# A two-layer transformer block on one core: order of the feed-forward work, and the grouping of the value product

## What was changed

The transposed probabilities of two query tiles now lie side by side for each tile of keys. The value product takes query tiles 2m and 2m + 1 together: one matmul of 256 columns for each head and tile of keys, and one of 128 for the last tile of keys, which only the second query tile needs. The keys of a product are divided over two steps, 2m + 3 and 2m + 4. The sixth projection of the next pair moves from step 3 to step 2, and the transpose of the inverses and its copy from step 2 to step 3. The scores of step 4 wait for that copy in every pair that has one before it. ScalarE takes y one step later, and takes the transposed hidden tile ahead of the exponentials of step 7. On VectorE the feed-forward work of a step comes ahead of the copy of the transposes, the projection copies and the inversion. The update of x stays last.

```diff
--- before.py
+++ after.py
@@ -187,7 +187,7 @@
         k_pair = carve3(2, T)
         v_pair = carve3(2, TB, 2 * AD)
         probs = carve3(4, T)
-        probsT = carve3(4, T)
+        probsT = carve3(4, TB, 2, P)
         yT = carve3(AP, T)
         neg_max = carve3(2 * TB)
         denom = carve3(2, 2 * TB)
@@ -510,6 +510,7 @@
 
         COPIES_BEFORE = [sum(1 + k // GT for k in range(i)) for i in range(TB + 1)]
         COPIES = COPIES_BEFORE[TB]
+        GROUPS = TB // 2
 
         def turned(n, i, hh, q):
 
@@ -523,10 +524,12 @@
             for q in range(1 + i // GT):
                 w = min(GW, (i + 1) * P - q * GW)
                 eng.wait_ge(a["pT"], turned(n, i, hh, q))
-                if q == 0:
-
-                    eng.wait_ge(a["pv"], ONE + TB * n + i - 1 + (i == 0 and not prev))
-                to, frm = probsT[:, 2 * (i % 2) + hh, q * GW:q * GW + w], bank(turn_bank(i, hh, q))[:, 0:w]
+                if q == 0 and (i >= 2 or prev):
+
+                    eng.wait_ge(a["pv"], ONE + GROUPS * n + i // 2 - 1)
+                keys = slice(GT * q, GT * q + w // P)
+                to = probsT[:, 2 * (i // 2 % 2) + hh, keys, i % 2, :]
+                frm = bank(turn_bank(i, hh, q))[:, 0:w].rearrange("p (k t) -> p k t", t=P)
                 if hh == 0:
                     eng.activation(to, frm, ACT.Copy).then_inc(a["t0_sb"], 1)
                 else:
@@ -537,7 +540,7 @@
         TAKEN_BY_SCALAR = (0, 2, 4)
 
 
-        AHEAD = {0: (0, 1), 1: (2, 3), 2: (4,), 3: (5,)}
+        AHEAD = {0: (0, 1), 1: (2, 3), 2: (4, 5)}
         AHEAD_BANKS = (1, 3)
 
         def take_projection(eng, n, parity, m, frm):
@@ -947,7 +950,7 @@
 
                 def take_y(n, p, half):
 
-                    act.wait_ge(a["pv"], ONE + TB * n + GT * half + GT)
+                    act.wait_ge(a["pv"], ONE + GROUPS * n + GROUPS // 2 * (half + 1))
                     apart(act)
                     act.activation(yT[:, ds(p, 1), half * GW:(half + 1) * GW].rearrange("p o t -> p (o t)"), bank(6),
                                    ACT.Copy).then_inc(a["y"], 1)
@@ -958,21 +961,23 @@
                             take_turned(act, n, step - 1, 0, prev)
                         elif prev:
                             take_turned(act, n - 1, TB - 1, 0, True)
+                        if tile is not None and not first and step == 7:
+                            take_hidden_tile(TB * (b - 1) + tile)
                         for hh in range(2):
                             u = 2 * step + hh
                             act.wait_ge(a["max"], ONE + 2 * TB * n + u + 1)
                             row = probs[:, 2 * (step % 2) + hh, 0:(step + 1) * P]
                             act.activation(row, row, ACT.Exp, bias=neg_max[:, u:u + 1], scale=-1.0,
                                            accum_out=denom[:, parity, u:u + 1]).then_inc(a["exp"], 1)
-                        if prev and step == 1:
+                        if prev and step == 2:
                             take_y(n - 1, p - 1, 1)
                         if next_turn is not None:
                             for m in AHEAD.get(step, ()):
                                 if m in TAKEN_BY_SCALAR:
                                     take_projection(act, n + 1, 1 - parity, m, AHEAD_BANKS[m % 2])
-                        if prev and step == 2:
+                        if prev and step == 3:
                             take_inverses(n - 1, AHEAD_BANKS[1])
-                        if step == GT + 1:
+                        if step == GT + 2:
                             take_y(n, p, 0)
                         if tile is not None and not first:
                             m = TB * (b - 1) + tile
@@ -980,8 +985,6 @@
                                 take_rows_tile(m)
                             if step == 1:
                                 tanh_tile(m)
-                            if step == 7:
-                                take_hidden_tile(m)
                     if next_turn is None:
                         take_turned(act, n, TB - 1, 0, True)
                         if next_b is not None:
@@ -1330,8 +1333,6 @@
                         pe.wait_ge(a[name + "_sb"], ONE + 2 * n + g + 1)
                     else:
                         pe.wait_ge(a["max"], ONE + 2 * TB * (n - 1))
-                    if m == 5:
-                        pe.wait_ge(a["inv_sb"], ONE + n - 1)
                     project(n, turn, parity, m, AHEAD_BANKS[m % 2])
 
                 def turn_inverses(n, to):
@@ -1355,7 +1356,7 @@
                         if i == GT and hh == 0:
                             if next_turn is not None:
                                 pe.wait_ge(a["v_sb"], ONE + 2 * n + 4)
-                            else:
+                            if prev:
                                 pe.wait_ge(a["inv_sb"], ONE + n)
                         for at in range(0, (i + 1) * P, GW):
                             w = min(GW, (i + 1) * P - at)
@@ -1363,22 +1364,27 @@
                                              start=True, stop=True)
                         last.then_inc(a["s"], 1)
 
-                def values_of(n, parity, i):
-
-                    if i == 0:
-
-                        pe.wait_ge(a["v_sb"], ONE + 2 * n + 2)
-                        pe.wait_ge(a["y"], ONE + 2 * n)
-                    if i == GT:
-                        pe.wait_ge(a["y"], ONE + 2 * n + 1)
-                    pe.wait_ge(a["t0_sb"], ONE + COPIES * n + COPIES_BEFORE[i + 1])
-                    pe.wait_ge(a["t1_sb"], ONE + COPIES * n + COPIES_BEFORE[i + 1])
-                    for kk in range(i + 1):
+                def values_of(n, parity, m, half):
+
+                    last_key = 2 * m + 1
+                    if half == 0:
+                        if m == 0:
+
+                            pe.wait_ge(a["v_sb"], ONE + 2 * n + 2)
+                            pe.wait_ge(a["y"], ONE + 2 * n)
+                        if m == GROUPS // 2:
+                            pe.wait_ge(a["y"], ONE + 2 * n + 1)
+                        pe.wait_ge(a["t0_sb"], ONE + COPIES * n + COPIES_BEFORE[2 * m + 2])
+                        pe.wait_ge(a["t1_sb"], ONE + COPIES * n + COPIES_BEFORE[2 * m + 2])
+                    for kk in range(half * (m + 1), (half + 1) * (m + 1)):
+                        first_query = 1 if kk == last_key else 0
+                        cols = slice((2 * m % GT + first_query) * P, (2 * m % GT + 2) * P)
                         for hh in range(2):
-                            last = pe.matmul(bank(6)[hh * AD:(hh + 1) * AD, i % GT * P:(i % GT + 1) * P],
-                                             v_pair[:, parity, kk, hh * AD:(hh + 1) * AD], probsT[:, 2 * (i % 2) + hh, kk * P:(kk + 1) * P],
-                                             start=(kk == 0), stop=(kk == i), skip_group_check=True)
-                    last.then_inc(a["pv"], 1)
+                            last = pe.matmul(bank(6)[hh * AD:(hh + 1) * AD, cols], v_pair[:, parity, kk, hh * AD:(hh + 1) * AD],
+                                             probsT[:, 2 * (m % 2) + hh, kk, first_query:2, :].rearrange("p a t -> p (a t)"),
+                                             start=(kk == 0), stop=(kk == last_key), skip_group_check=True)
+                    if half:
+                        last.then_inc(a["pv"], 1)
 
                 def turn_probs(n, i, hh, prev):
 
@@ -1404,24 +1410,24 @@
                 def pair(n, p, parity, prev, next_turn, tile):
                     for step in range(TB):
                         scores_of(n, parity, step, prev, next_turn)
+                        if prev and step == 3:
+                            if next_turn is not None:
+                                pe.wait_ge(a["v_sb"], ONE + 2 * n + 4)
+                            turn_inverses(n - 1, AHEAD_BANKS[1])
                         if step == 0 and prev:
                             turn_probs(n - 1, TB - 1, 0, True)
-                            values_of(n - 1, 1 - parity, TB - 2)
+                            values_of(n - 1, 1 - parity, GROUPS - 2, 1)
                             turn_probs(n - 1, TB - 1, 1, True)
                         elif step:
                             turn_probs(n, step - 1, 0, prev)
-                            if step >= 2:
-                                values_of(n, parity, step - 2)
+                            if step >= 3:
+                                values_of(n, parity, (step - 3) // 2, (step - 3) % 2)
                             elif prev:
-                                values_of(n - 1, 1 - parity, TB - 1)
+                                values_of(n - 1, 1 - parity, GROUPS - 1, step - 1)
                             turn_probs(n, step - 1, 1, prev)
                         if next_turn is not None:
                             for m in AHEAD.get(step, ()):
                                 project_next(n + 1, AP // 2 * b + next_turn, 1 - parity, m)
```

(35 more changed lines are left out.)

## The computation

```python
# second layer, attention (causal)
q = einsum('qdh,bcd->bhcq', Q, h); k = einsum('qdh,bcd->bhcq', K, h); v = einsum('vdh,bcd->bhcv', V, h)
att = einsum('bhcq,bhCq->bhcC', q, k) / d_query
att = where(causal, att, -inf)
p = softmax(att, axis=-1)
y = einsum('bhcC,bhCv->bhcv', p, v)
z = einsum('dvh,bhcv->bcd', W, y) * scale
x = x + ga * z
# second layer, feed-forward: blocks of 16 are quantised to a grid of 4 bits
gate = fp4_linear(h, w_gate); up = fp4_linear(h, w_up)
x = x + gb * fp4_linear(silu(gate) * up, w_down)
```

## The kernel as it stood

| | before |
|---|---|
| time, median of 3 runs | 2172.62 us (2169.3 to 2179.96) |
| the profiled execution: time | 2183.07 us |
| the profiled execution: span | 2181.2 us |
| TensorE matmul busy | 1882.2 us (86%) |
| TensorE weight load busy | 1123.1 us (51%) |
| VectorE busy | 1296.0 us (59%) |
| ScalarE busy | 1066.4 us (49%) |
| share of TensorE in the chain that ended last | 64% |
| share of the value product (line 1378) in that chain | 11% |

### Its profile

How to read it: one execution, slowest core, us unless ns; L and a number is a source line. 1 busy time by engine, 2 the same in 40 slices (tenths; PEclk the granted TensorE clock), 3 DMA queues, 4 the chain that set the end, 5 groups by cost and what they waited for, 6 DMA issues and landing times.

```text
span 2181.2 us, 42154 instructions
## 1 busy us (share of the span) xinstructions
PE 1882.2 (86%) x13185; PEld 1123.1 (51%) x13185; DVE 1296.0 (59%) x3135; ACT 1066.4 (49%) x2212; POOL 279.3 (13%) x283
## 2 busy tenths in 40 slices
PE   6888631999998899999999999999999899999954
PEld 3555421222222256666766666756666666666643
DVE  5767795223333355555566676557667656676756
ACT  2333111766776455565455555345555535555511
POOL 3444432000000000000200000020000020000120
PEclk8999855988998899999999999999999999999987
DMA  3000089788787001011000100101001000100100
GB/s 105 1 0 0 20 122 156 89 94 92 87 97 80 17 15 28 14 27 28 15 15 15 27 14 14 25 15 28 14 14 27 15 24 15 28 13 13 28 20 10
DMA packets 78107, 79.66 MB, mean 37 GB/s; under 512 B 4901, under 2 KB 58662, under 8 KB 77847
## 3 DMA queue, kind: packets, MB, share of 16 engines
q1 hardware_dynamic: 77975, 78.08, 22.9%
HBM read 70.06 MB, written 7.60 MB: 36 GB/s over the span
## 4 chain that ended last, share of the span: by engine, by line
PE 64%; issue 13%; DVE 8%; DMA 7%; ACT 4%; POOL 2%; SPq 1%; DVEq 1%; ACTq 0%; POOLq 0%; PEldq 0%
PE banks L1362 14%; PE banks L1400 13%; PE banks L1378 11%; PE banks L1319 5%; DMA arena<-wT_dram 4%; PE banks L1239 3%; PE banks L1230 3%; PE banks L1322 3%; PE banks L1514 2%; ACT arena L965 2%; DMA parts_dram<-arena 1%; ACT arena L926 1%; PE banks L1262 1%; DVE arena L553 1%; PE banks L1484 1%
## 5 line engine op out<-in xcount | busy, mean ns | idle before, releaser
L1772 DVE CUSTOM_DVE_ANT_0 arena<-banks,mod_rows 128x640 f32<-128x640 f32 (+7 forms) x512 | 369.5, 755 | 209.5 <-PE banks L1362 166.5
L965 ACT ACTIVATE arena<-arena 128x640 f32<-128x640 f32 (+7 forms) x512 | 392.8, 770 | 91.1 <-DVE arena L1772 88.3
L1362 PE MATMUL banks<-arena 64*128 64x512 f32 (+3 forms) x1536 | 344.0, 519 | 41.5 <-DVE arena L553 24.3
L1400 PE MATMUL banks<-const,arena 128*128 128x128 f32 x2304 | 363.7, 285 | 2.0 <-DVE arena L533 0.8
L531 ACT ACTIVATE arena<-banks 128x512 f32<-128x512 f32 (+3 forms) x384 | 174.6, 489 | 367.8 <-PE banks L1400 365.6
L1400 PEld LDWEIGHTS banks<-const,arena 128*128 128x128 f32 x2304 | 246.0, 141 | 158.9 <-issue 141.8
L1378 PE MATMUL banks<-arena 128*64 128x128 f32 x4608 | 308.1, 278 | 2.6 <-DVE arena L533 2.0
L926 ACT ACTIVATE arena<-banks 128x1024 f32<-128x1024 f32 x256 | 247.0, 1023 | 87.4 <-PE banks L1230 85.3
L533 DVE COPY arena<-banks 128x512 f32<-128x512 f32 (+3 forms) x384 | 202.0, 554 | 115.0 <-PE banks L1400 112.1
L1378 PEld LDWEIGHTS banks<-arena 128*64 128x64 f32 x4608 | 246.6, 136 | 44.5 <-issue 41.9
L1362 PEld LDWEIGHTS banks<-arena 64*128 64x128 f32 x1536 | 153.0, 187 | 179.1 <-issue 131.2
(11 more groups left out here) (189 smaller groups left out, 2006.4 us busy)
## 6 DMA issues: line engine op xcount, KB each, us to landing
arena<-wT_dram SPq DMA_DIRECT2D x64, 512.0 KB, 22.5
mod_rows<-inv_dram SPq DMA_DIRECT2D x64, 256.0 KB, 4.1
arena<-in_qkv SPq DMA_DIRECT2D x34, 192.0 KB, 3.9
arena<-parts_dram SPq DMA_DIRECT2D x48, 128.0 KB, 5.6
parts_dram<-arena SPq DMA_DIRECT2D x8, 384.0 KB, 8.5
x<-in_x SPq DMA_DIRECT2D x4, 512.0 KB, 9.1
wT_dram<-arena SPq DMA_DIRECT2D x8, 256.0 KB, 4.7
arena<-in_r_const SPq DMA_DIRECT2D x1, 1536.0 KB, 6.6
```

Of the source, the lines that this page charges most:

```text
L965: act.activation(row, row, ACT.Exp, bias=neg_max[:, u:u + 1], scale=-1.0, accum_out=denom[:, parity, u:u + 1]).then_inc(a["exp"], 1)
L1362: last = pe.matmul(bank(2 * hh + at // GW)[:, 0:w], q_pair[head, parity, i * P:(i + 1) * P], k_pair[head, parity, at:at + w], start=True, ...
L1400: last = pe.transpose(bank(turn_bank(i, hh, q))[:, kk % GT * P:(kk % GT + 1) * P], probs[:, 2 * (i % 2) + hh, kk * P:(kk + 1) * P], ident)
L1772: dve.tensor_tensor_reduce(out=probs[:, 2 * (step % 2) + hh, 0:w], in0=banks[:, 2 * hh:2 * hh + 2, :].rearrange("p n t -> p (n t)")[:, 0:w ...
```

## Measured

New time over old: 1.0269, so slower.

| | before | after |
|---|---|---|
| time, median (same session, 4 runs each) | 2171.69 us (2169.3 to 2179.96) | 2231.89 us (2226.26 to 2236.39) |
| ratio, with its 95% interval | 1 | 1.0269 (1.023 to 1.0308) |
| span of the profiled execution | 2181.2 us | 2227.0 us |
| TensorE matmul busy | 1882.2 us | 1866.4 us |
| share of VectorE in the chain that ended last | 8% | 17% |

The kernel became 60 us slower. The spans differ by 46 us only, because the profiled execution of the kernel before, with 2183.07 us, took 11 us more than its median. TensorE did not get more work: its busy time fell by 16 us. What grew is the time in which it stood still.

What follows compares the result with a forecast made beforehand. TensorE was taken to set the pace in attention's head pairs. Terms 0.1 + 1.1 + 0.8 + 0.3 - 0.4 = 1.9 us in each of 21 pairs, 40 us off 2172.6, gave 2133, stated as 2135 us, range 2100 to 2166.

Steps and rivals of the forecast that it cites:

- The step that failed: VectorE, pairs with feed-forward work: that work moves into its wait for the transposes, giving 0.8 us back at step 6's scores.
- a way to the other side: Inverse copy 1 us, thin step 4 and later y another 1 us, delayed copies holding transposes: near 2195 us; slower 0.09.
- The value product: TensorE's value product: 80 instructions a pair instead of 144, same columns streamed, so about 0.1 us a pair saved.
- The early copy of the hidden tile: Down projection: its 1.12 us wait for ScalarE's hidden-tile copy, now before the exponentials, gives 1.1 us back a pair.
- Late maxima: Scores of step 6: 2.65 us where the rate gives 1.98, maxima late behind feed-forward work; 0.8 us back a pair.
- The scores of step 4: Their 0.88 us wait for the last projection copy becomes 0.6 us for the inverse copy: 0.3 us back a pair.
- The thin step 4: Step 4 keeps one key tile of values instead of three to cover two maxima: 0.4 us lost at step 5.

## Review

### Why the prediction was wrong

The forecast was 2135 us, 37 us faster; the kernel took 2231.89 us, 60 us slower. A pair of heads runs in steps 0 to 7, and 21 pairs carry feed-forward work; times "a pair" are for those.

**The main cause.** VectorE now does its feed-forward work ahead of the copies that empty the banks of the transposes, and TensorE's next transposes wait for those copies. In the whole kernel that wait grew from 0.8 to 81.2 us. Most of it hangs on three rounding operations in step 5: with these alone put back behind the copies the kernel took 2180.57 us, 51 of the 60 us back. Their own length is the smaller part. Undisturbed they take 0.53 us each and leave a gap of 0.55 us before the transposes of step 6; in the changed kernel two of them took 1.48 and 1.47 us, and the gap was 2.45 us. The change also sends the inverse sums off one step later, so that GpSimd's multiply by them runs beside the rounding. With GpSimd's multiply cut to 8 columns and nothing else touched, the rounding took 0.53 us again, the wait for the copies fell from 81.2 to 43.2 us, and the kernel took 2170.33 us, as fast as before: the 43 us that stay are offset by, among others, the down projection's wait of 23.6 us, which is gone, and 9 us less busy time of the scores.

So the loss comes from two moves together, work put ahead of the copies and a multiply put beside that work. Neither undone alone brings the old kernel back: with VectorE's whole order put back the kernel took 2199.41 us, and with the sixth projection and the inverses in their old steps 2209.48 us, because there the multiply slowed an operation of step 4 that the new order had also put ahead of a copy, and the copy of the sixth projection held the scores of step 4 by 2.19 us.

**The step that failed** was "With that work moved into the time in which VectorE waits for the transposes, I count 0.8 us back". It took a gain from this move and put what the later copies cost at nothing; they cost 3.7 us a pair. In step 5 there was no such time: the trace before shows the copies starting at the moment the second maximum ended, with the feed-forward work after them. In step 7 VectorE idled 0.45 us before the copies, and operations that take 1.9 us were put there. Work put in front pushed these copies back. The forecast had named this, delayed copies that hold the next transposes, as a way to the other side, near 2195 us, without a term in its sum. It is what happened: 2.45 us at step 6 and 1.2 us at step 0 of each pair with feed-forward work, 3.7 x 21 = 77 us.

**Point by point:**

- The value product saves about 0.1 us a pair: right. 512 columns of two heads take 1.08 us in 8 instructions and took 1.09 us in 16; added up over one pair at full clock the product takes 9.54 us instead of 9.63. Nearly half the instructions are gone, and the columns, which stay the same, set the time. Over the kernel even this gain does not show (busy 310.8 us instead of 308.1, at a lower mean clock).
- The early copy of the hidden tile gives back 1.1 us a pair: right. The wait of the down projection was 23.6 us in the whole kernel and is gone.
- Late maxima give back 0.8 us at step 6: right in size, in part by luck. The scores of step 6 fell from 2.65 to 1.78 us. The new order alone brings this (1.78 us in the kernel before with VectorE's new order). But with VectorE's old order in the changed kernel they took 1.87 us too: there GpSimd's multiply has left step 4, where it had stretched one operation from 0.52 to 1.29 us, and the forecast did not know of that.
- The scores of step 4 wait 0.6 instead of 0.88 us: wrong in size and in sign. They wait 1.25 us for the copy of the inverses, which stands behind both exponentials of step 3; over the kernel 35.1 us instead of 24.3.
- The thin step 4 costs 0.4 us at step 5: about right (1.86 us for the scores instead of 1.57). The grouping, with y and the hidden copy, cost 6.5 us in all when it was measured alone: the scores waited 0.67 us more at step 6 and 1.06 us more at step 1, which ate the 1.1 us of the hidden copy.
- That the placement moves GpSimd's multiply, and that this matters to VectorE, was not in the forecast at all. The placement cost 22 us with either order of VectorE, but by different waits. With the new order the copies of the transposes hold TensorE by 81.2 us instead of 50.2, and the scores of step 4 wait 12.9 us less. With the old order the up projection waits 24.6 us instead of 2.5, for a product behind the copy of the sixth projection, and the scores of step 4 wait 10.8 us more.

The idle times add up: copies +80.4, inverses against sixth projection +10.8, maxima 2.8 - 8.6 = -5.8, hidden copy -23.6, together +62 us. TensorE's busy time fell by 16 us beside that (the transposes took 9 us more, the scores 7 us less). That makes 46 us, which is the difference of the two profiled spans, 2227.0 - 2181.2. The medians differ by 60 us; the other 14 us are how far the two profiled executions lie from their medians (2183.07 against 2171.69, and 2228.82 against 2231.89), and no line explains them.

### What to carry to other kernels

Before work is moved ahead of an operation on the same engine, look whether the engine idles in front of that operation. If its input is already there, the work put in front uses up the slack of whoever waits, and the rest is handed on in full: here 1.6 us of rounding cost 0.55 us of waiting, and the 1.9 us by which it grew cost 1.9 us more. Judge each step of a repeating schedule by itself: the three rounding operations of step 5 put back returned 51 us, and the whole order put back 32 us. When a change delays a small producer (here a transpose of sums), follow it through the transfer to the engine at its end, and see which of the other engines' operations it will then run beside.

### What the runs showed of the hardware

VectorE and GpSimd can hold each other up on float32 operands in SBUF. In the changed kernel the first rounding operation had started (1539.92) when GpSimd's first multiply began (1540.01), and took its normal 0.52 us; the second and third, both begun while a multiply ran, took 1.48 and 1.47 us, about 0.95 us more each. Over the attention of the last three batches the three took 1025, 1398 and 839 ns on average, and 526, 537 and 525 ns with the narrow multiply. GpSimd lost too: its two multiplies took 3.07 us, and 2.51 us in the kernel before. The masked maximum, with one input in PSUM, kept its mean of 754 or 755 ns in all kernels. The Trainium skill says this in "SBUF — State Buffer", section "Who interferes with whom": a VectorE instruction with two SBUF inputs contends with a GpSimd instruction that reads SBUF, and one blocks until the other ends. The trace agrees. The third operation ended 0.38 us after the two multiplies did (1543.46 and 1543.08); with the rounding put back behind the copies it was the first operation that took 1.52 us, it too ended 0.38 us after the multiplies (1524.72 and 1524.34), and the other two took 0.52 us. So the excess looks like one wait at a time and not like a slower rate. It was not confined to operations with two inputs in SBUF: in the kernel with the grouping alone an operation with one (line 474, a TENSOR_SCALAR of 128x352) took 1.30 us beside the multiply, and 0.34 us in the changed kernel. The profile shows the lost time as busy time of VectorE, not as idle time.

Idle time of TensorE was followed by a lower clock in some pairs. After the 2.45 us gap that ended at 1544.51 the granted clock fell from 1.00 to 0.50, the lower of the two levels, for some 3.5 us (windows of the changed kernel: length, busy time of TensorE, of its weight loads, VectorE, ScalarE and GpSimd; then granted clock, DMA share and GB/s):

```profile
1544.00:1545.00 1.00, 0.49 (x5) 0.52 (x6) 1.00 (x3) 0.00 (x0) 0.00 (x0) 1.00 0.00 0
1545.00:1546.00 1.00, 1.00 (x12) 0.69 (x10) 1.00 (x3) 0.83 (x3) 0.00 (x0) 0.89 0.00 0
1546.00:1547.00 1.00, 1.00 (x7) 0.67 (x4) 0.94 (x4) 1.00 (x4) 0.00 (x0) 0.50 0.00 0
...
1549.00:1550.00 1.00, 1.00 (x6) 0.39 (x4) 0.00 (x0) 0.00 (x0) 0.00 (x0) 0.91 0.06 16
```

Six transposes took 1.54 us there instead of 0.88, and the scores after them 2.34 us instead of 1.99. After the equal gap of the next pair, 2.60 us up to 1588.33, the granted clock stayed at 1.00. With the narrow multiply, where the gap of step 6 is 0.55 us, the mean granted clock from 1150 to 2050 us was 1.00 instead of 0.98, and the transposes' busy time fell by 9 us at the same count; that belongs to the 61 us it gave back. That the gaps are the cause is not shown: the kernel with the grouping alone idled only 2.0 us before its transposes and also had 0.98.
